# Zeroing unwanted edge columns of a graph network: a multiply on GpSimd in place of a mask product on TensorE

## The edit

The mask products on PE and the mask rows are gone in all three layers. In their place GpSimd multiplies relu's output, in place, by a tile of ones and zeros in bf16, which a DMA spreads over 128 partitions (128 KB of SBUF written per chunk). The multiply of a chunk is issued behind the gather of a later chunk. Statistics and the store of the chunk now wait for the multiply and no longer for relu.

```diff
@@ edge_rows (layer 1) @@
+            ss, lm = ph.sb("ed_same", [C, ES, CW], U8), ph.sb("ed_last", [C, ES, CW], BF)
+            behind = 4
             def gpsimd(pool):
+                def gather(k):
+                    # the two sets of four gathers of chunk k, with the waits of before
...
+                def keep_last(k):
+                    i, j = divmod(k, ES)
+                    wait_use(pool, in_l[j], i, 16)
+                    for m in range(2):
+                        wait_use(pool, rl_d[j], i, 2, m + 1)
+                        pool.sem_inc(gate, 1)
+                        pool.tensor_tensor(ho[:, j, m, :], ho[:, j, m, :], lm[:, j, :], ALU.mult).then_inc(masked[j], 1)
                 def end():
+                    for k in range(EC + behind):
+                        if k < EC:
+                            gather(k)
+                        if k >= behind:
+                            keep_last(k - behind)
             def sync(sp):
+                def load_last(i, j):
+                    sp.dma_start(lm[:, j, :], line(r_last, i * ES + j)).then_inc(in_l[j], 16)
                 def load(i, j):
-                    wait_use(sp, mm_d[j], i - 1, 2)
                     wait_use(sp, scn[j], i - 1)
                     sp.dma_start(ss[:, j, :], line(r_same, k)).then_inc(in_s[j], 16)
-                    sp.dma_start(mk[0:1, j, :], by_chunk(r_neg_edge)[k]).then_inc(in_m[j], 16)
                 def store_dst(i, j):
-                    wait_use(sp, rl_d[j], i, 2)
+                    wait_use(sp, masked[j], i, 2)
                     sp.dma_start(hd[1][k], ho[:, j, :, :]).then_inc(sto_d[j], 16)
+                    if not isinstance(i, int) or (i + 1) * ES + j < EC:
+                        load_last(i + 1, j)
             def tensor(pe):
                 def dst(i, j):
-                    wait_use(pe, in_m[j], i, 16)
...
-                        pe.matmul(o, ones_row[:, :], mk[:, j, :], start=True, stop=False)
-                        pe.matmul(o, w1[:, 0, m * C:(m + 1) * C], xd[:, j, :], start=False, stop=True).then_inc(mm_d[j], 1)
+                        pe.matmul(o, w1[:, 0, m * C:(m + 1) * C], xd[:, j, :], start=True, stop=True).then_inc(mm_d[j], 1)
             def vector(dve):
                 def statistics(i, j):
-                        wait_use(dve, rl_d[j], i, 2, m + 1)
+                        wait_use(dve, masked[j], i, 2, m + 1)
@@ edge_layer (layers 2 and 3; mb is 2 and 1) @@
             def gpsimd(pool):
+                behind = l_dst + 1
+                # gather(k) with the four gathers of before, then keep_last(k - behind), as in layer 1
+                def keep_last(k):
+                    i, j = divmod(k, slots)
+                    wait_use(pool, in_l[j], i, 16)
+                    for m in range(mb):
+                        wait_use(pool, rl_d[j], i, mb, m + 1)
+                        pool.sem_inc(gate, 1)
+                        pool.tensor_tensor(dst_out(i, j, m), dst_out(i, j, m), lm[:, j, :], ALU.mult).then_inc(masked[j], 1)
             def load_dst(eng, i, j):
-                eng.dma_start(mk[0:1, j, :], by_chunk(r_neg_edge)[k]).then_inc(in_c[j], 16)
             def tensor(pe):
                 def dst(i, j):
-                        pe.matmul(o, ones_row[:, :], mk[:, j, :], start=n != 2, stop=False, skip_group_check=n == 2)
```

More of the change, by code:

```diff
@@ L50 @@
 TILES, CHUNKS = -(-NODES // W), -(-EDGES // CW)
-MASK = -3.0e38
 def runs(numbers):
@@ L246, in build @@
     r_rs = dram("row_rsqrt_deg_dst", (E,))
-    r_neg_edge = dram("row_neg_edge", (EP,), BF)
+    r_last = dram("row_last", (EP,), BF)
     r_out = dram("row_out_node", (E,), I32)
@@ L265, in build @@
         ident = sb("ident", [128, 128])
-        ones_row = sb("ones_row", [128, 128], BF)
-        mask_rows = sb("mask_rows", [128, ES, CW], BF)
         wroot = [None, None, None, None]
@@ L312, in build @@
         stood = [0] * ES
-        STEPS, CONSTANTS = 28, 12
+        STEPS, CONSTANTS = 28, 10
         def prepare_edges(ph):
@@ L335, in prepare_edges @@
             pos_n, dif, deg, root, halves = (ph.sb(n, [PS, TS]) for n in ("pos_n", "edge_dif", "degree", "rsqrt_degree", "edge_halves"))
-            neg, same_row = ph.sb("neg_edge", [PS, TS], BF), ph.sb("same_row", [PS, TS], U8)
+            same_row = ph.sb("same_row", [PS, TS], U8)
+            last_row = ph.sb("last_row", [PS, TS], BF)
             sidx = ph.sb("out_node", [PS, TS], I32)
             own_zero_row = ph.sb("own_zero_row", [P, 1], I32)
-            pad_b, pad_m = ph.sb("pad_zero", [1, EP - E], U8), ph.sb("pad_mask", [1, EP - E], BF)
+            pad_b = ph.sb("pad_zero", [1, EP - E], U8)
+            pad_l = ph.sb("pad_last", [1, EP - E], BF)
             last_node, pair = ph.sb("last_node", [1, EC], I32), ph.sb("pair", [1, EC], I32)
@@ L378, in behind_load @@
                         sp.dma_start(pad(r_same), pad_b[:, :]).then_inc(ob, 16)
-                        sp.dma_start(pad(r_neg_edge), pad_m[:, :]).then_inc(ob, 16)
+                        sp.dma_start(pad(r_last), pad_l[:, :]).then_inc(ob, 16)
                         sp.dma_start(pad(r_ew), zero_row[0:1, 0:EP - E]).then_inc(ob, 16)
@@ L396, in behind_load @@
                         sp.dma_start(flat(r_same), same_row[:, :]).then_inc(ob, 16)
-                        sp.dma_start(flat(r_neg_edge), neg[:, :]).then_inc(ob, 16)
+                        sp.dma_start(flat(r_last), last_row[:, :]).then_inc(ob, 16)
                 def end():
@@ L423, in gpsimd @@
                 pool.iota(pos_t[:, :].rearrange("p (k g) -> p k g", g=EG), pattern=[[CW, EC], [1, EG]], base=0, channel_multiplier=EG).then_inc(cst, 1)
-                pool.memset(ones_row[:, :], 1.0).then_inc(cst, 1)
-                pool.memset(mask_rows[:, :, :], 0.0).then_inc(cst, 1)
                 pool.memset(ones[:, :], 1.0).then_inc(cst, 1)
@@ L429, in gpsimd @@
                 pool.memset(pad_b[:, :], 0).then_inc(cst, 1)
-                pool.memset(pad_m[:, :], MASK).then_inc(cst, 1)
+                pool.memset(pad_l[:, :], 0.0).then_inc(cst, 1)
                 vectors = [(bias[1], "b1"), (bias[2], "brel2"), (bias[3], "brel3")]
@@ L520, in behind_scales @@
                         link(dve.tensor_tensor(sidx[:, :], dif[:, :], pos_n[:, :], ALU.add))
-                        link(dve.tensor_scalar(neg[:, :], last[:, :], -MASK, MASK, ALU.mult, ALU.add))
+                        link(dve.tensor_copy(last_row[:, :], last[:, :]))
                         assert done[0] == STEPS
@@ L903, in edge_rows @@
         def edge_rows(ph, ps, st_d):
-            names = "coefficients turned column spread message scan self z dst_product dst_relu rows rows_out in_same in_mask used"
-            co_s, tu, ev, spr, msg, scn, slf, zz, mm_d, rl_d, tr, ev_t, in_s, in_m, used = (ph.slots(f"ed_{x}", ES) for x in names.split())
+            names = "coefficients turned column spread message scan self z dst_product dst_relu rows rows_out in_same in_last masked used"
+            co_s, tu, ev, spr, msg, scn, slf, zz, mm_d, rl_d, tr, ev_t, in_s, in_l, masked, used = (ph.slots(f"ed_{x}", ES) for x in names.split())
             half, sto_d, sto_t, sto_h = (ph.slots(f"ed_{x}", ES) for x in ("half", "dst_stored", "rows_stored", "src_stored"))
@@ L919, in edge_rows @@
             xs, ms, se, xd = (ph.sb(f"ed_{n}", [C, ES, CW]) for n in ("src", "message", "sum", "dst"))
-            ss, mk = ph.sb("ed_same", [C, ES, CW], U8), mask_rows
+            ss, lm = ph.sb("ed_same", [C, ES, CW], U8), ph.sb("ed_last", [C, ES, CW], BF)
+            behind = 4
             ho, tb = ph.sb("ed_ho", [C, ES, 2, CW]), ph.sb("ed_rows", [P, ES, EG, C])
@@ L939, in gpsimd @@
             def gpsimd(pool):
-                def end():
[L941 to L951, removed]
+                def gather(k):
+                    i, j = divmod(k, ES)
+                    for part, (to, idx) in enumerate(((ts, src_c), (td, dst_c))):
+                        wait_use(pool, tu[j], i - 1, 2, part + 1)
+                        if part == 0:
+                            wait_use(pool, used[j], i - 1)
+                        pool.sem_inc(gate, 1)
+                        for g in range(EG):
+                            t = k * EG + g
+                            pool.indirect_dma_start(to[:, j, g, :], None, h0[0:N, :],
+                                                    bass.IndirectOffsetOnAxis(ap=idx[:, t:t + 1], axis=0)).then_inc(gat[j], 16)
@@ new lines, in keep_last @@
+                def keep_last(k):
+                    i, j = divmod(k, ES)
+                    wait_use(pool, in_l[j], i, 16)
[3 more added lines that the diff above has]
+                        pool.tensor_tensor(ho[:, j, m, :], ho[:, j, m, :], lm[:, j, :], ALU.mult).then_inc(masked[j], 1)
+                def end():
+                    for k in range(EC + behind):
[3 more added lines that the diff above has]
+                            keep_last(k - behind)
@@ L953, in gpsimd @@
                 return ES, [], end
```

(51 more changed lines are left out.)

## The program it belongs to

```python
h = jnp.maximum(_layernorm(x), 0.0)
def _gcn_conv(x, src, dst, ew, W, b, n):
    xw = x @ W
    deg = segment_sum(ew, dst, n) + 1.0
    dinv = rsqrt(deg)
    agg = segment_sum((dinv[src] * ew * dinv[dst])[:, None] * xw[src], dst, n)
    return agg + xw / deg[:, None] + b
def _graph_conv(x, src, dst, ew, Wrel, brel, Wroot, n):
    agg = segment_sum(ew[:, None] * x[src], dst, n)
    return agg @ Wrel + brel + x @ Wroot
xn = bn(h, g0, be0)                                             # bn: statistics over all nodes
h = bn(relu(_gcn_conv(xn, ..., W1, b1)), g1, be1)               # layer 1: 128 -> 256
h = bn(relu(_graph_conv(h, ..., Wrel2, brel2, Wroot2)), g2, be2)  # layer 2: 256 -> 256
h = bn(relu(_graph_conv(h, ..., Wrel3, brel3, Wroot3)), g3, be3)  # layer 3: 256 -> 128
return x + h
```

## The kernel as it stood

| what | value |
|---|---|
| median of 3 runs | 3295.07 us |
| profiled execution, its own time | 3295.96 us |
| its span in the profile | 3294.2 us |
| busy share PE / DVE / ACT / POOL | 85% / 80% / 72% / 42% |
| DMA | 1105.54 MB, mean 336 GB/s |
| layer 1, about | 390 to 1045 us |
| layer 2, about | 1110 to 2005 us |
| layer 3, about | 2105 to 2755 us |
| POOL DMA_INDIRECT of layer 1, mean | 984 ns (source rows), 1149 ns (destination rows) |
| POOL MEMSET of 98x1280 f32 / of 128x1024 bf16 | 1158 ns / 947 ns |
| DVE TENSOR_TENSOR, both inputs in SBUF, 128x512 f32, mean | 683 ns |
| DVE scan 128x512, mean in layer 1 | 1285 ns |

### Its profile

How to read it: one execution, slowest core, us unless ns; L and a number is a source line. 1 busy time by engine, 2 the same in 40 slices (tenths; PEclk the granted TensorE clock), 3 DMA queues, 4 the chain that set the end, 5 groups by cost and what they waited for, 6 DMA issues and landing times. The chain is left out here.

```text
span 3294.2 us, 52225 instructions
## 1 busy us (share of the span) xinstructions
PE 2795.3 (85%) x12641; PEld 1988.1 (60%) x12641; DVE 2644.8 (80%) x5725; ACT 2362.7 (72%) x4169; POOL 1387.7 (42%) x1207
## 2 busy tenths in 40 slices
PE   4666599999997999999999999799999998544542
PEld 4666355555554677777777777666666665433432
DVE  8998499999998888888888899789999999433332
ACT  6999377777775788888888888577777776333331
POOL 2766666666651321111111220243333330376575
PEclk9999799999998999999999999899999999555555
DMA  7999499999997799999999999689999998999997
GB/s 263 344 343 322 153 355 362 357 362 359 367 339 266 287 365 360 362 361 359 362 361 358 360 366 334 232 305 354 357 356 357 357 358 290 329 362 372 380 364 224
DMA packets 333188, 1105.54 MB, mean 336 GB/s; under 512 B 55579, under 2 KB 100239, under 8 KB 283935
## 3 DMA queue, kind: packets, MB, share of 16 engines
q1 hardware_dynamic: 213440, 909.25, 74.6%
q10 hardware_dynamic: 56638, 118.97, 9.7%
q0 software_dynamic: 63008, 76.21, 9.7%
HBM read 599.13 MB, written 498.21 MB: 333 GB/s over the span
## 5 line engine op out<-in xcount | busy, mean ns | idle before, releaser
L1370 POOL DMA_INDIRECT l_ed_gathered<-agg_rows,pos_cols x392 | 462.1, 1179 | 1267.7 <-PE l_ps L1382 655.5
L1249 DVE TENSOR_TENSOR dense_tiles<-dense_tiles,l_dn_top 128x512 fp32r<-128x512 f32 x784 | 493.8, 683 | 119.4 <-ACT l_dn_top L1217 118.0
L1190 PE MATMUL l_ps<-l_dn_top,wroot_top 128*128 128x512 f32 x1176 | 482.2, 410 | 25.8 <-DVE dense_tiles L1249 14.2
L1190 PE MATMUL l_ps<-l_dn_top,wroot_rest 128*128 128x512 f32 x1176 | 465.8, 396 | 0.0
L1190 PE MATMUL l_ps<-dense_tiles,wroot_top 128*128 128x512 f32 x1176 | 465.7, 396 | 0.0
L1217 ACT ACTIVATE l_dn_top<-dense_tiles 128x512 fp32r<-128x512 f32 x784 | 447.8, 623 | 24.5 <-PEq L94 22.2
L830 PE MATMUL l_ps<-l_dn_columns,w_fold 128*128 128x512 f32 x784 | 379.2, 606 | 0.0
L1204 ACT ACTIVATE l_dn_ho<-l_ps,bias_fold 128x512 f32<-128x512 f32 x392 | 267.8, 684 | 119.5 <-PE l_ps L1190 118.9
L1839 PE MATMUL out_ps<-ident,dense_tiles 128*128 128x128 f32 x784 | 184.9, 414 | 184.1 <-ACT dense_tiles L1826 184.1
L686 ACT ACTIVATE norm_ln_ho<-norm_ln_x,norm_ln_nbias,norm_ln_rstd 128x128 f32<-128x128 f32 x784 | 302.3, 481 | 26.0 <-DVE norm_ln_nbias L635 26.0
L1855 DVE TENSOR_TENSOR out_od_ot<-out_ps,x_tiles 128x512 f32<-128x512 f32 x196 | 134.6, 691 | 230.7 <-PE out_ps L1839 224.1
(11 more groups left out here) (254 smaller groups left out, 6364.3 us busy)
## 6 DMA issues: line engine op xcount, KB each, us to landing
h_dense<-l_dn_ho SPq DMA_DIRECT2D x188, 1024.0 KB, 10.5
dense_tiles<-h_dense SPq DMA_DIRECT2D x188, 1024.0 KB, 8.7
l_dn_rows<-h_rows SPq DMA_DIRECT2D x98, 520.0 KB, 6.5
h_rows<-norm_ln_ho SPq DMA_DIRECT2D x97, 520.0 KB, 4.2
h_dst<-l_ed_ho SPq DMA_DIRECT2D x98, 512.0 KB, 10.1
norm_ln_x<-in_x SPq DMA_DIRECT2D x97, 512.0 KB, 5.4
x_tiles<-in_x SPq DMA_DIRECT2D x97, 512.0 KB, 14.5
out<-out_od_ot SPq DMA_DIRECT2D x97, 512.0 KB, 12.7
```

The source lines that it names most:

```text
L1190: ins = pe.matmul(o, a, b, start=t == 0, stop=t == len(terms) - 1)
L1249: dve.tensor_tensor(rest[:, j, k, cc], hi[:, j, k, cc], top[:, j % 2, k, cc].bitcast(FP), ALU.subtract).then_inc(spl[j], 1)
L1370: pool.indirect_dma_start(tg[:, j, g, :], None, tab[n - 1][:, :], bass.IndirectOffsetOnAxis(ap=pos_c[:, t:t + 1], axis=0)).then_inc(gat[j] ...
```

## Expected

PE was taken to set the pace, with DVE and DMA close seconds, and Pool to take over in layer 1. Sum: 3295 + 20 (layer 1) - 5 (layers 2 and 3) = 3310 us, range 3262 to 3355.

## On the chip

Run time went up by 18.5%.

The kernel after takes 3904.13 us (median of 8 runs, 3900.57 to 3909.83) against 3295.09 us before: a ratio of 1.1847 (95% interval 1.1834 to 1.1860), 609 us slower.

The account below looks back on a forecast made before the run.

Parts of the forecast that it names:

- a gain of 5 us: Layers 2 and 3 together: 5 us gained of a possible 32, after losses to DVE interference and the masks' broadcast.
- in layers 2 and 3 Pool has room: Layers 2 and 3: Pool is busy only 32 and 65 us of 165, so the added multiplies fit.
- the full granted clock of the kernel before: All three layers: PE is busy practically without a gap, at full granted clock.
- a loss of 5 to 45 us, likeliest 20: Layer 1: runs at Pool's pace, 13.3 to 14.2 us a chunk instead of 13.2 less 0.44, over 49 chunks.
- two-input operations getting in each other's way: Layers 2 and 3: DVE, with 1.0 to 1.9 us a chunk left, loses part of it if Pool's operations interfere.
- PE's saving: All layers: 245 mask products removed at 0.22 us each free PE of 54 us, if nothing else takes over.
- The other side: Multiply under 1 us fits Pool's slack, layer 1 breaks even, layers 2 and 3 keep most gain: about 3268 us; faster 0.32.

## Review

### Why the prediction failed

**Main cause, missed altogether.** The prediction gave layers 2 and 3 a gain of 5 us because GpSimd had room there. They lost 560 of the 609 us. GpSimd's room was beside the point: its queue is in order, the multiply had been put behind a gather that waits for PE's turn of the same round, and VectorE's statistics of that round, with the scans behind them, wait for the multiply. PE's next round waits for the scans. Three engines that had worked side by side took turns. The main cause of the loss is this loop, made by the multiply's place in the queue. With the multiplies of layers 2 and 3 issued one chunk earlier, in front of that gather, and no work changed, the kernel took 3361.8 us and not 3904.1. With the multiplies cut to 8 of 512 columns at the old place it still took 3745.9, layer 3 982.7 us against 997.7 with whole ones and 690.3 with the earlier place. The step that failed is "in layers 2 and 3 Pool has room": it weighed an engine's busy time and did not follow where in the queue the result that others wait for comes out.

**The clock, not foreseen.** The prediction took the full granted clock of the kernel before for given. In layers 2 and 3 the mean granted clock fell to 0.91 and 0.89. In one round of layer 3, after a pause of PE of 5.2 us, the next products ran at 0.50 (1.2 GHz), 3.54 us for four and not 1.79; with the four that follow, an estimate from that round is 2.3 us lost to the clock of the roughly 7 that a chunk grew by. No run took the clock's part out by itself; it went away with the loop.

**Layer 1, right in sign, with two causes where one was named.** Forecast was a loss of 5 to 45 us, likeliest 20, because GpSimd would become the pace; measured was 41.0 us. That this lies in the range is partly luck, as a second cause that the sum left out made up much of it. The multiply was priced at 0.9 to 1.3 us and took 1.17. By the Trainium skill, "GPSIMD Engine Reference", section "3.1 Elementwise — side-by-side cycle accounting", a two-input operation costs about 2.6 cycles an element at 1.2 GHz, an estimate of 1.11 us for 512. The trace agrees within 8%, with 1165 ns in layer 1 and 1198 for the larger group of layers 2 and 3. But GpSimd's time is only about half of what whole multiplies cost, 26 of 53 us. VectorE's scans, which read two tensors of SBUF, went from a mean of 1.29 us to 2.72 us while a multiply ran beside them, 45 scans took 122.5 us and not 58.0, and VectorE was then busy 97% of the layer. With a fill of the same length, which reads nothing, the scans stayed at 1.28 us, and layer 1 fell from 701.2 to 674.2 us, 17 us over before, near the 20 forecast for GpSimd's part alone; with multiplies of 8 columns it was 648.1, less than the 656.8 before the change. The Trainium skill, "SBUF — State Buffer", section "SBUF: two separate sides", has this as an exclusive lock of a shared port pair, which a VectorE operation with two SBUF inputs meets only against a GpSimd operation that reads SBUF; both halves of that sentence are what these two runs show. The prediction mentioned two-input operations getting in each other's way, but for layers 2 and 3 and without a price.

**PE's saving.** The prediction put 0.22 us on a product, 54 us in all "if nothing else takes over", and let 5 of the 32 us of layers 2 and 3 come off. With the products alone removed the kernel took 3276.8 us, 17 us less than 3294.0. By its trace layer 3 gave back 10.1 of its 10.8 us, layer 2 4.9 of 21.6 and layer 1 5.7 of 21.6. So the price of a product held in layer 3, where VectorE was 92% busy, and in layer 2 four fifths of it turned into idle time of PE, which waits for ScalarE's eviction. The busy shares alone did not tell these layers apart.

**DMA.** The spreads of 128 KB a chunk were priced at about 0.36 us each where the DMA engines were full, which would be 35 us over the 98 chunks of layers 2 and 3. Loading one row in their place made the kernel with the earlier place 7 us faster (3361.8 to 3354.5) with overlapping intervals.

**Smaller readings.** The period of a chunk before the change was 20.4 us in layer 2 and 13.8 in layer 3, edge product to edge product, and not 17.6 to 18 and 13.2; VectorE's slack in layer 2 was so 2.2 us a chunk and not 1.9. And 13.3 to 14.2 us against 13.2 over 49 chunks is 5 to 49 us, not 5 to 45. None of this would have moved the forecast to the measured time.

**The other side.** The way named for a faster kernel (multiplies under 1 us, 3268 us) had its price wrong, and a lower price would not have saved it: with multiplies of 0.2 us the kernel still took 3745.9 us, as layer 3 kept its loop.

The kernel with the earlier place is still 67.9 us over before: layer 1 +44, layer 3 +19, layer 2 +4. What these 19 us in layer 3 are was not settled; a multiply there took 2.9 us in the mean, 3.4 where it ran beside VectorE's two-input operations, and the statistics wait for it.

### What to carry to other kernels

When work is moved to an engine with time to spare, follow one result round: what stands in front of it in that queue, what this waits for, and what stands behind the reader in the reader's own queue. If the chain comes back to where it began within one round, its length is the new period, whatever the busy shares say; putting the moved work in front of the blocking wait, one chunk earlier, can undo it. Before such a move, remove the old work alone and time it: that is what the move can win if its replacement costs nothing. Here it was 17 us, and the replacement at its better place cost 85 us on top of that (3361.8 against 3276.8).

### What was not expected of the hardware

- VectorE's scan of 128x512 with two SBUF inputs took 3.6 us and not 1.28 when two GpSimd multiplies (2.29 us together) ran beside it, which is its own time and theirs in a row. By the profile the scan had begun 0.2 us before them, and still it was the one that stretched. Beside a GpSimd fill of 1.18 us it did not change.
- It holds the other way round: in layer 3, with the multiply issued earlier, one GpSimd multiply took 3.41 us instead of 1.18; four of VectorE's subtractions with two SBUF inputs, back to back, had begun 0.1 us before it and took 2.48 us.
- A bare semaphore count in GpSimd's queue, with four indirect gathers in front of it, released VectorE while two of them had yet to start (count seen at 2524.0, last gather until 2527.4), where a multiply at the same place came behind them (2806.08, after a last gather until 2806.06).
- After a pause of 5.2 us TensorE's granted clock was 0.50 in the next 4 us of products, and 1.00 in a stretch that began 5.9 us after the pause ended.
- TensorE at 600 of 600 us gave back 4.9 of 21.6 us when work was taken from it, and in another layer, at 398 of 400 us, 10.1 of 10.8.
